# A feed-forward block's second product in three passes of rounded halves, one quarter behind the next group's first product

**Profile.** How to read it: one execution, slowest core, us unless ns; L and a number is a source line. 1 busy time by engine, 2 the same in 40 slices (tenths; PEclk the granted TensorE clock), 3 DMA queues, 4 the chain that set the end, 5 groups by cost and what they waited for, 6 DMA issues and landing times.

```text
span 122.4 us, 5577 instructions
## 1 busy us (share of the span) xinstructions
PE 113.5 (93%) x2476; PEld 80.6 (66%) x2476; DVE 86.3 (71%) x203; ACT 61.4 (50%) x118; POOL 40.4 (33%) x74
## 2 busy tenths in 40 slices
PE   6799799999999999999999999999999999999920
PEld 2377285477658467647765845665699988898920
DVE  4242998954994998899499499689955174636691
ACT  3292927553672856855466294514785134524200
POOL 8310133304209348208404701700606611120250
PEclk9999999999999999999999999999999999999995
DMA  3877687687577678658661000000000001102033
GB/s 70 273 251 233 183 241 235 187 241 211 164 226 234 182 230 213 183 141 244 193 176 58 5 0 5 5 0 5 5 5 0 0 5 47 38 26 62 1 85 86
DMA packets 10679, 14.55 MB, mean 119 GB/s; under 512 B 1056, under 2 KB 6560, under 8 KB 10656
## 3 DMA queue, kind: packets, MB, share of 16 engines
q1 hardware_dynamic: 10224, 13.84, 38.8%
q10 hardware_dynamic: 432, 0.36, 1.1%
HBM read 13.15 MB, written 1.05 MB: 116 GB/s over the span
## 4 chain that ended last, share of the span: by engine, by line
PE 81%; DMA 9%; DVE 2%; SPq 2%; issue 2%; POOL 1%; POOLq 1%; ACT 1%; ACTq 0%
PE ps L347 25%; PE ps L316 10%; PE ps L299 10%; PE ps L366 9%; DMA parts<-in_weights 9%; PE ps L281 5%; PE ps L327 4%; PE ps L359 3%; PE ps L360 3%; PE ps L361 3%; PE ps L268 2%; PE ps L269 2%; PE ps L337 2%; PE ps L372 2%; PE ps L294 2%
## 5 line engine op out<-in xcount | busy, mean ns | idle before, releaser
L347 PE MATMUL ps<-parts 128*128 128x512 f32 x64 | 34.9, 632 | 0.9 <-POOL parts L719 0.9
L468 ACT ACTIVATE qx<-ps,bqm,small_sb 128x256 f32<-128x256 f32 x32 | 15.4, 563 | 17.9 <-PE ps L299 15.5
L575 DVE TENSOR_REDUCE top<-ps 128x16 f32<-128x768 f32 x16 | 15.2, 949 | 13.0 <-PE ps L299 13.0
L583 DVE STREAM_TRANSPOSE pT<-pr 128x1024 f32<-128x1024 f32 x16 | 19.6, 1230 | 0.0
L719 POOL TENSOR_TENSOR parts<-parts,wcol 128x256 f32<-128x256 f32 x16 | 9.8, 613 | 26.2 <-DMA parts<-in_weights 23.4
L488 ACT ACTIVATE pr<-pr 128x768 f32<-128x768 f32 x16 | 13.5, 844 | 9.1 <-DVE pr L577 9.1
L481 ACT ACTIVATE vx<-ps 32x288 f32<-32x288 f32 x32 | 13.6, 424 | 7.3 <-PE ps L281 6.7
L316 PEld LDWEIGHTS ps<-vx,pT 128*32 128x32 f32 x1024 | 11.9, 111 | 7.8 <-issue 7.7
L577 DVE TENSOR_TENSOR pr<-ps,top 128x768 f32<-128x768 f32 x16 | 15.3, 957 | 0.6
L299 PEld LDWEIGHTS ps<-kx,qx 32*128 32x128 f32 x512 | 15.5, 188 | 0.0
L299 PE MATMUL ps<-kx,qx 32*128 32x48 f32 x512 | 15.1, 266 | 0.0
(11 more groups left out here) (78 smaller groups left out, 147.9 us busy)
## 6 DMA issues: line engine op xcount, KB each, us to landing
parts<-in_weights SPq DMA_DIRECT2D x32, 320.0 KB, 3.7
xr<-in_x SPq DMA_DIRECT2D x8, 128.0 KB, 4.3
xT<-in_x_t SPq DMA_DIRECT2D x7, 128.0 KB, 3.9
out<-yo SPq DMA_DIRECT2D x3, 256.0 KB, 2.3
v_masks_sb<-in_v_masks SPq DMA_DIRECT2D x1, 200.0 KB, 4.0
late_sb<-in_late ACTq DMA_DIRECT2D x1, 192.0 KB, 5.3
xT<-in_x_t ACTq DMA_DIRECT2D x1, 128.0 KB, 3.8
wqkT<-in_w_qk_t SPq DMA_DIRECT2D x1, 128.0 KB, 3.6
```

Source lines behind the costliest of these rows:

```text
L347: mm = pe.matmul(w_ps, parts[:, c, 0:D], parts[:, c, D:], start=(c % CH == 0), stop=(c % CH == CH - 1), skip_group_check=True)
L468: act.activation(qx[:, :, u, :], q_ps(b).rearrange("p (m q) -> p m q", q=QB), ACT.Identity, bias=bqm[:, u:u + 1], scale=qm[:, u:u + 1]).th ...
L575: dve.tensor_reduce(t3, s4, AX.X, ALU.max).then_inc(max_found, 1)
L583: dve.transpose(pT[:, b % 2, 2 * n:2 * n + 2, :, :, :].rearrange("p c m w q -> p (c m w q)"), pr[:, 2 * n:2 * n + 2, :, :].rearrange("p c ...
```

**Starting point.**

| | before |
|---|---|
| time, median of 3 runs | 124.48 us (123.64 to 125.18) |
| profiled execution: its time, its span | 124.21 us, 122.4 us |
| TensorE matmul busy, weight load busy | 113.5 us (93%), 80.6 us (66%) |
| VectorE, ScalarE, GpSimd busy | 86.3, 61.4, 40.4 us |
| `ff_out` (L366) matmul records, busy | 96, 11.6 us |
| `ff_tile` (L372) matmul records, busy | 32, 3.7 us |
| chain that ended last: TensorE's share | 81% |

**Computes.**

```python
# x: (8, 256, 128) float32; attention has 16 heads and a window of 8 keys to either side
x = layernorm(x + attention(x))
W1 = einsum('k,kir,kro->io', w, A1, B1)      # (128, 512), 32 primitives of rank 64
W2 = einsum('k,kir,kro->io', w, A2, B2)      # (512, 128)
h = gelu(x @ W1)                             # 2048 tokens x 512
x = layernorm(x + h @ W2)                    # 2048 tokens x 128
```

**Change tried.** The GELU's result `hT` is rounded to float32r by GpSimd (`hh`), and VectorE subtracts to get the rest (`hl`); W2 is split in the same way (`w2h`, `w2l`) when it is copied. Each product of the second matmul becomes three float32r passes: high by high, high by low, low by high. On TensorE a quarter of the next group's `ff_in` now goes ahead of each quarter of `ff_out`, and the sums of the groups alternate between banks 6 and 7; the last group's sums go to banks 0 to 3. The chunks of the weights go through a ring of 16 slots, to make room for the new tiles.

```diff
-        parts = sb("parts", [P, 2 * CH, D + F])
+        parts = sb("parts", [P, RING, D + F])
         w1h = sb("w1h", [P, F], F32R)
         w1l = sb("w1l", [P, F], F32R)
         w2t = sb("w2t", [P, F])
-        w2 = sb("w2", [P, FI, D])
+        w2h = sb("w2h", [P, FI, D], F32R)
+        w2l = sb("w2l", [P, FI, D], F32R)
 
         hT = sb("hT", [P, FI, GT * P])
+        hh = sb("hh", [P, FI, GT * P], F32R)
+        hl = sb("hl", [P, FI, GT * P], F32R)
...
-        ff_ps = ps[:, 6, :]
-        fl_ps = [ps[:, 4 + t, 0:D] for t in range(GT)]
+        fl_ps = [ps[:, t, 0:D] for t in range(GT)]
+
+        def ff_ps(g):
+            return ps[:, 6 + g % 2, :]
...
+                if c >= RING:
+
+                    sp.wait_ge(chunk_done, c - RING + 1)
+                sp.dma_start(parts[:, c % RING, :], weights_v[:, c, :]).then_inc(chunk_loaded[c % PAIR], 16)
...
+            def product(o, t, i, start, stop):
+                tokens = slice(t * P, (t + 1) * P)
+                pe.matmul(o, hh[:, i, tokens], w2h[:, i, :], start=start, stop=False, skip_group_check=True)
+                pe.matmul(o, hh[:, i, tokens], w2l[:, i, :], start=False, stop=False, skip_group_check=True)
+                return pe.matmul(o, hl[:, i, tokens], w2h[:, i, :], start=False, stop=stop, skip_group_check=True)
+
             def ff_out(g, i):
-                pe.wait_ge(h_done, FI * g + i + 1)
+                pe.wait_ge(h_high, FI * g + i + 1)
+                pe.wait_ge(h_low, FI * g + i + 1)
+                if i == 0 and g > 1:
+                    pe.wait_ge(zz_made, g - 1)
                 for t in range(GT):
-                    mm = pe.matmul(ff_ps[:, t * D:(t + 1) * D], hT[:, i, t * P:(t + 1) * P], w2[:, i, :],
-                                   start=(i == 0 and t == 0), stop=(i == FI - 1), skip_group_check=True)
-                return mm
+                    mm = product(ff_ps(g)[:, t * D:(t + 1) * D], t, i, i == 0 and t == 0, i == FI - 1)
+                mm.then_inc(h_used, 1)
 
             def ff_tile(g, t, i):
-                pe.wait_ge(h_done, FI * g + i + 1)
-                return pe.matmul(fl_ps[t], hT[:, i, t * P:(t + 1) * P], w2[:, i, :],
-                                 start=(i == 0), stop=(i == FI - 1))
+                pe.wait_ge(h_high, FI * g + i + 1)
+                pe.wait_ge(h_low, FI * g + i + 1)
+
+                pe.wait_ge(h_done, FI * g + t + 1)
+                return product(fl_ps[t], t, i, i == 0, i == FI - 1)
...
             ff_in(0, 2)
             ff_in(0, 3)
             project_out(b)
-            pe.wait_ge(w2_copied, 1)
+            pe.wait_ge(w2_high, 1)
+            pe.wait_ge(w2_low, 1)
             pe.wait_ge(normalised, B)
-            for i in range(FI):
-                mm = ff_out(0, i)
-            mm.then_inc(ff_ready, 1)
-            turn_x1(B - 2)
-            for g in range(1, GROUPS - 1):
-                ff_in(g, 0)
-                ff_in(g, 1)
-                ff_in(g, 2)
-                pe.wait_ge(zz_made, g)
-                ff_out(g, 0)
-                if g == 1:
-                    turn_x1(B - 1)
-                ff_in(g, 3)
-                ff_out(g, 1)
-                ff_out(g, 2)
-                ff_out(g, 3).then_inc(ff_ready, 1)
+            for g in range(GROUPS - 1):
+                for i in range(FI):
+                    ff_in(g + 1, i)
+                    ff_out(g, i)
+                    if i == 1 and g < 2:
+                        turn_x1(B - 2 + g)
 
             g = GROUPS - 1
-            for i in range(FI):
-                ff_in(g, i)
-            pe.wait_ge(zz_made, g)
+            for i in range(2):
+                for t in range(GT):
+                    ff_tile(g, t, i)
             for t in range(GT):
-                ff_tile(g, t, 0)
-            for t in range(GT):
-                ff_tile(g, t, 1)
                 ff_tile(g, t, 2)
                 ff_tile(g, t, 3).then_inc(tile_ready, 1)
...
-                    act.wait_ge(ff_ready, g)
+                    act.wait_ge(h_low, FI * (g - 1) + i + 1)
                 act.activation(hT[:, i, :], h_ps[i], ACT.Gelu_apprx_tanh).then_inc(h_done, 1)
...
-            act.activation(w2[:, :, :].rearrange("p i d -> p (i d)"), w2_ps, ACT.Copy).then_inc(w2_copied, 1)
+            act.activation(w2h[:, :, :].rearrange("p i d -> p (i d)"), w2_ps, ACT.Copy).then_inc(w2_high, 1)
             gelu(0, 2)
             gelu(0, 3)
-            copy_x1T(B - 2)
             for g in range(1, GROUPS):
                 gelu(g, 0)
-                if g == 1:
-                    copy_x1T(B - 1)
-                for i in range(1, FI):
-                    gelu(g, i)
+                gelu(g, 1)
+                if g < 3:
+                    copy_x1T(B - 3 + g)
+                gelu(g, 2)
+                gelu(g, 3)
...
-                dve.wait_ge(ff_ready, g + 1)
+                dve.wait_ge(h_used, FI * (g + 1))
                 if g > 0:
                     dve.wait_ge(yo_made, GT * g)
-                dve.tensor_tensor(zz[:, :, :], ff_ps.rearrange("p (t d) -> p t d", t=GT),
+                dve.tensor_tensor(zz[:, :, :], ff_ps(g).rearrange("p (t d) -> p t d", t=GT),
                                   x1[:, g * GT:(g + 1) * GT, :], ALU.add).then_inc(zz_made, 1)
...
+            def scale_group(g):
                 if g >= 2:
                     dve.wait_ge(stored[g % 2], 16 * (g // 2))
                 dve.wait_ge(rstd2_made, g + 1)
                 for t in range(GT):
                     scale_tile(g, t)
+
+            def split_h(g, i):
+                dve.wait_ge(h_high, FI * g + i + 1)
+                if g > 0:
+
+                    dve.wait_ge(h_used, FI * (g - 1) + i + 1)
+                dve.tensor_tensor(hl[:, i, :], hT[:, i, :], hh[:, i, :], ALU.subtract).then_inc(h_low, 1)
...
+            split_h(0, 0)
             moments(B - 2)
             split_x1T(B - 3)
+            split_h(0, 1)
+            dve.wait_ge(w2_high, 1)
+            dve.tensor_tensor(w2l[:, :, :].rearrange("p i d -> p (i d)"), w2_ps,
+                              w2h[:, :, :].rearrange("p i d -> p (i d)"), ALU.subtract).then_inc(w2_low, 1)
             add_residual(B - 1)
             moments(B - 1)
-            split_x1T(B - 2)
-            finish(0)
-            split_x1T(B - 1)
-            for g in range(1, GROUPS - 1):
+            split_h(0, 2)
+            split_h(0, 3)
+            for g in range(GROUPS - 1):
+                split_h(g + 1, 0)
+                split_h(g + 1, 1)
+                if g < 2:
+                    split_x1T(B - 2 + g)
+                split_h(g + 1, 2)
+                if g == GROUPS - 2:
+                    split_h(g + 1, 3)
                 finish(g)
+                if g < GROUPS - 2:
+                    split_h(g + 1, 3)
+                scale_group(g)
...
+            def round_h(g, i):
+                pool.wait_ge(h_done, FI * g + i + 1)
+                if g > 0:
+
+                    pool.wait_ge(h_used, FI * (g - 1) + i + 1)
+                pool.tensor_copy(hh[:, i, :], hT[:, i, :]).then_inc(h_high, 1)
+
+            round_h(0, 0)
+            round_h(0, 1)
+            normalise_z(B - 2)
+            round_h(0, 2)
+            round_h(0, 3)
             normalise_z(B - 1)
 
             for g in range(GROUPS - 1):
+                for i in range(FI):
+                    round_h(g + 1, i)
```

More of the change, by code:

```diff
@@ L29 @@
 PAIR = 2
+RING = 16
 PAIRS = 2 * CH // PAIR
@@ L192, in block_kernel @@
         x1T_split = sem("x1T_split")
-        composed = sem("composed")
+        chunk_done = sem("chunk_done")
         w1_copied = sem("w1_copied")
@@ L198, in block_kernel @@
         w2_ready = sem("w2_ready")
-        w2_copied = sem("w2_copied")
+        w2_high = sem("w2_high")
+        w2_low = sem("w2_low")
         h_ready = sem("h_ready")
         h_done = sem("h_done")
-        ff_ready = sem("ff_ready")
+        h_high = sem("h_high")
+        h_low = sem("h_low")
+        h_used = sem("h_used")
         tile_ready = sem("tile_ready")
@@ L228, in load_chunk @@
                     sp.wait_ge(chunk_loaded[c % PAIR], 16 * (c // PAIR))
-                sp.dma_start(parts[:, c, :], weights_v[:, c, :]).then_inc(chunk_loaded[c % PAIR], 16)
+                if c >= RING:
+                    sp.wait_ge(chunk_done, c - RING + 1)
+                sp.dma_start(parts[:, c % RING, :], weights_v[:, c, :]).then_inc(chunk_loaded[c % PAIR], 16)
             load_xT(1)
@@ L346, in compose @@
                         pe.wait_ge(w1_split, 1)
[L347 to L350, removed]
+                    pe.matmul(w_ps, parts[:, c % RING, 0:D], parts[:, c % RING, D:], start=(c % CH == 0),
+                              stop=(c % CH == CH - 1), skip_group_check=True).then_inc(chunk_done, 1)
                 done_chunks[0] += count
@@ L511, in _ @@
                 if b == 3:
-                    act.wait_ge(composed, 1)
+                    act.wait_ge(chunk_done, CH)
```

(11 more changed lines are left out.)

**After the run.** The kernel now needs 7.7% more time.

| | before | after |
|---|---|---|
| time, median | 124.83 us (123.64 to 126.25, 4 runs) | 133.38 us (132.73 to 133.71, 4 runs) |
| profiled execution: its time, its span | 124.21 us, 122.4 us | 133.45 us, 131.5 us |
| TensorE matmul busy | 113.5 us | 118.6 us |
| VectorE, ScalarE, GpSimd busy | 86.3, 61.4, 40.4 us | 99.0, 61.7, 52.6 us |

The kernel became slower: ratio 1.077, 95% interval 1.073 to 1.082. Some executions ran at a lower clock; the ratios, and the times given for the experiments, leave those out.

A forecast was written before the change was run, and what follows sets the result against it. The prediction took TensorE to bound the kernel from 93.5 us to the last product; 124.5 + 7.2 (passes) - 0.9 (GELU wait) + 0.4 (start) = 131.2 us, range 127.5 to 134.5.

The forecast's parts named there:

- the sum: Whole kernel: 124.5 us before, plus 7.2 for passes, minus 0.9 for the order, plus 0.4 at the start, giving 131.2 us.
- The pass: Second feed-forward matmul on TensorE: 0.11 us per rounded 128-column pass, paced by weight load; 0.335 us a product instead of 0.223.
- a group of about 8.2 us: Middle group of the kernel: 6.4 us before plus 1.8 us for the added passes, about 8.2 us.
- all on TensorE's path: Second feed-forward matmul: the extra time over 64 products adds 7.2 us, all of it on TensorE's path.
- a gain of 0.9 us: New order on TensorE: removes the wait for the GELU, 100.55 to 101.50 us, saving 0.9 us.
- Neither sets the pace: Within a group: VectorE at 6.0 us, GpSimd with some 7 us for four roundings, so neither sets the pace.
- The start: Start of the changed stretch: 0.4 us added for rounding the first group and the weights.
- The ring of 16 slots: Loads of the weight chunks: they should find their slots in the ring free.

**Why the direction and the size came out, and where the sum was wrong.**

**Main cause.** Each product of the second matmul became three passes of 0.11 us on TensorE instead of two, and TensorE set the pace: in the kernel after it is never idle from 93.79 us to the last product of group 2 (the third of four groups) at 118.84 us, and the end follows that product. With the new order alone, with float32 products on the unrounded hidden values, the kernel took 125.9 us (the kernel before 123.7 beside it). With the new order and three passes, but no rounding and subtraction of the hidden values on the other engines, it took 131.0 us, and with the whole change 133.4 us. So the passes cost 5.1 us, the new order by itself about 2, and the making of the halves 2.4, at the start and in the tail.

Taking away only the third pass gave back almost nothing: with the rounding and the subtraction kept but float32 products, the kernel took 133.0 us. TensorE then waited 3.14 us for VectorE, and the granted clock behind that wait was 0.52 for 6.3 us, about the lower level of 1.2 GHz; two quarters took 6.26 us there and the next two 3.18. The wait and the low clock, 3.1 us each, make up nearly all of the 6.4 us by which TensorE came later to group 2's last product than with the order alone (25.96 for 19.52 us). What that run would have taken without the low clock was not tried.

**The pass was priced rightly.** The prediction took 0.11 us for a pass of 128 columns, paced by the weight load, and a group of about 8.2 us; passes came 0.11 us apart and groups took 8.2 and 8.4 us. That the load sets the pace was shown: with 64 instead of 128 moving columns passes stayed 0.11 us apart, with 64 instead of 128 stationary columns they came 0.06 us apart. The Trainium skill, page TensorE: Matmul & The Clock Gate, section LDWEIGHTS, has a load's time go with the columns of the stationary operand, over 1.2 in ns, which makes 107 and 53 ns as an estimate; the traces agree, with 0.11 and 0.06 us.

**The sum took the wrong stretch.** The prediction added 0.112 us for all 64 products, 7.2 us, "all on TensorE's path". Only 48 are on it. In the kernel after the end follows group 2's sums: VectorE needs 4.56 us for group 2 before it takes the last group's tiles, and the last group's 16 products run beside that. The term is 48 times 0.1115 = 5.35 us, which is just the difference measured between three passes and float32 products in the same order.

**The new order was taken for a gain of 0.9 us; it cost about 2.** The 0.9 us are the stretch from 100.55 to 101.50 us of the kernel before, in which its chain of waits runs through ScalarE. But TensorE was not idle there: it still had a quarter of the first product to do, and its timeline shows a wait of 0.26 us.

```profile
100.61 0.39 PE L360 MATMUL ps<-x1l,w1h 128*128 128x512 f32 x1
100.84 0.40 PE L361 MATMUL ps<-x1h,w1l 128*128 128x512 f32 x1
101.50 2.94 PE L366 MATMUL ps<-w,hT 128*128 128x128 f32 x24 [0.26 <-ACT hT L499]
```

The 24 records behind the wait took 2.94 us, the next 24 took 2.68, so about 0.5 us was to be won. And the last group's first product, 2.8 us, moved from behind group 2's last product to ahead of it. In the run with the order alone TensorE took 19.52 us to that point for 17.27 us in the kernel before, and the profiled span was 124.5 for 122.4 us.

**"Neither sets the pace" held in the groups, by a small margin, and not at the ends.** VectorE was put at 6.0 us of 8.2 a group, GpSimd at 7 us to spare. VectorE was busy for 6.3 to 7.0, and as it took its instructions in the program's order, its waits for GpSimd count too. In the kernel after the low half of the last group's input was ready at 109.58 us, 1.1 us before TensorE took it up (110.67):

```profile
109.17 0.41 DVE L629 TENSOR_TENSOR x1l<-ps,x1h 128x256 fp32r<-128x256 f32 x1
```

In the run with float32 products and the halves still made, VectorE took group 1's sums 8.05 us after group 0's (102.37 to 110.42 us), no faster than with three passes, and there TensorE had to wait.

**The ends.** The start was put at 0.4 us. TensorE waited 1.02 us, until VectorE had subtracted the halves of W2 (93.01 to 93.69 us), but the stretch ahead ended 0.77 us earlier in this execution than in the kernel before, so 0.25 us was left. The ring of 16 slots for the chunks of the weights shows no cost in that. The hold-up of group 2's sums behind VectorE's last subtraction was missed; with the two exchanged it took 11.7 instead of 12.66 us from group 2's last product to the end.

That the forecast of 131.2 us came within 2.2 us of 133.4 is in part luck: a term too large by 1.85 us (7.2 for 5.35) made up for part of an order that was put at a gain of 0.9 and cost 2.25 on TensorE, and of a tail that grew by 1.07.

**What to carry to other kernels.**

Here a float32 product split into three rounded passes pays where the moving operand is long: at 512 columns three passes of 0.23 us take 0.70, and a float32 product of that length about 0.96 (two of them, in the composing of the weights, took 1.91 us in the kernel before). At 128 columns three passes of 0.11 us take 0.33, and a float32 product 0.22. Lengths between were not tried. Before work is moved along a pipeline, find the operation whose end the tail follows (here group 2's sums), and ask of each moved piece whether it now stands ahead of it. And where halves are made on other engines, price those engines' queues in order, with their waits and with both running at once. When a second chain is nearly as long as the first, shortening the first one brings a wait, and here the wait was followed by a low clock that took the rest of the gain; so look at the trace before calling the part that was taken away free.

**What the runs showed of the hardware.**

VectorE's scaling slowed down when GpSimd ran beside it. Four scalings took 1.12 us in the kernel before and in the run with the new order but no halves of the hidden values; in the kernel after they took 1.68 us, with GpSimd's roundings beside them in the timeline:

```profile
106.37 1.68 DVE L664 TENSOR_SCALAR yo<-zz,mv,rstd 128x128 f32<-128x128 f32 x4 [0.90 <-POOL rstd L813]
...
106.29 1.17 POOL L797 CAST hh<-hT 128x512 fp32r<-128x512 f32 x2
```

With four copies of the same size beside them (106.00 to 108.28 us, in the run with float32 products) they took 2.28 us, as long as the copies. A subtraction of one tile from another took 0.65 to 1.09 us; the long ones (two in 2.08 us, from 99.72 us in the kernel after) had roundings beside them. The Trainium skill, GPSIMD Engine Reference, section Specifications, says that GpSimd shares its interfaces to the on-chip memory with VectorE and that the two contend when VectorE has two inputs there or runs in a mode that uses two ports. The traces agree in that these operations slowed down, while the addition that reads one operand from the accumulation banks stayed at 0.68 to 0.69 us, also with a rounding beside it (at 102.66 us in the kernel after); that the ports are the reason was not tried by itself.

A matmul's weight load overlapped almost wholly with the streaming of the pass before it: with 64 stationary columns, passes of 128 moving columns came 0.06 us apart, and the streaming alone, as an estimate a quarter of the 0.23 us of a pass of 512 columns, is already 0.058.
